# The feed-forward's second product as single matmuls in the bank of the sums, the other pieces at new steps, and spike counting on GpSimd

### What does this kernel compute?

```python
def sliding_window_softmax(scores):          # WIN = 128, causal mask, blocks of keys
    m = max(sc, axis=-1)
    e = exp(sc - m)                          # 0 where masked
    return e / sum(e, axis=-1)
q, k, v = (heads(h @ W.T + b) for W, b in ...)
attn_scores = einsum('bhqd,bhkd->bhqk', q, k) / sqrt(16)
attn_scores = sliding_window_softmax(attn_scores)
attn_probs = softmax(attn_scores, axis=-1)   # over all keys
x = x + ga * (attn_out @ Wo.T + bo)

h = layernorm(x) * (1 + cb) + sb
g = square(relu(h @ W_fc.T))                 # 1024 channels
y = g @ W_proj.T                             # 256 channels: the second product
for _ in range(5):
    mem = 0.9 * mem + y - (mem > 1)
    count += (mem > 1)
x = x + gb * count / 5
```

### What was edited?

F2 is no longer a piece. Its 8 matmuls for each 128 tokens are issued one by one ("quanta") at four places of a step, by the table QUANTA, into columns 256 to 511 of the bank of the sums, spread over steps 22 to 45 counted from the first step of the 36 that the item's back half had before; the last ten of them fall into the next 36 steps, as do F1 12 to 15. The other pieces stand at new steps in two tables, FRONT and BACK, and the loop runs to step 288 + 54 in place of 288 + 40. TensorE issues products(n-7) ahead of sum_unit(n-1). ScalarE takes the second exponential of a unit as one instruction in place of two, and evacuates each finished sum of quanta. For all items but the last, GpSimd counts the spikes, with five comparisons and four additions per chunk; for the last one VectorE does it as before. The residual input x_res is loaded in four parts, each when its chunk of the item before is finished, and the diagonal mask of the scores is formed by the other operand order. GpSimd's split of the inverses uses r_p as its scratch in place of r_h, and BH and BT use rows of m_sb in place of acc.

```diff
-LAST = NUNIT + 40
+LAST = NUNIT + 54
...
-PLACES = {
-    (0, 0): ("T1", 0), (0, 1): ("T1", 1), (1, 0): ("T1", 2), (1, 1): ("T1", 3),
-    (2, 0): ("QK", 0), (3, 0): ("QK", 1), (4, 0): ("QK", 2), (5, 0): ("QK", 3), (6, 0): ("QK", 4), (7, 0): ("QK", 5), (7, 1): ("V", 0),
-    (8, 0): ("AT", 0), (8, 1): ("AT", 1), (9, 0): ("AT", 2), (9, 1): ("AT", 3),
-    (10, 0): ("O", 0), (10, 1): ("O", 1), (11, 0): ("O", 2), (11, 1): ("O", 3),
-    (12, 0): ("QK", 6), (12, 1): ("V", 1), (13, 0): ("QK", 7), (14, 0): ("V", 2), (15, 0): ("V", 3),
-    (16, 0): ("BH", 0), (17, 0): ("T2", 0), (17, 1): ("T2", 1), (20, 1): ("BT", 0), (22, 1): ("T2", 2), (23, 1): ("T2", 3),
-    (18, 0): ("F1", 0), (18, 1): ("F1", 1), (19, 0): ("F1", 2), (19, 1): ("F1", 3), (20, 0): ("F2", 0), (21, 0): ("F2", 1),
-    (22, 0): ("F1", 4), (23, 0): ("F1", 5), (24, 0): ("F1", 6), (24, 1): ("F1", 7), (25, 0): ("F2", 2), (26, 0): ("F2", 3),
-    (27, 0): ("F1", 8), (27, 1): ("F1", 9), (28, 0): ("F1", 10), (28, 1): ("F1", 11), (29, 0): ("F2", 4), (30, 0): ("F2", 5),
-    (31, 0): ("F1", 12), (32, 0): ("F1", 13), (33, 0): ("F1", 14), (33, 1): ("F1", 15), (34, 0): ("F2", 6), (35, 0): ("F2", 7),
-}
-FRONT = ("T1", "QK", "V", "BH", "BT")
+FRONT = {(2, 1): ('T1', 0), (1, 0): ('T1', 1), (1, 1): ('T1', 2), (5, 0): ('T1', 3), (3, 1): ('QK', 0), (5, 1): ('QK', 1), (6, 0): ('QK', 2), (13, 0): ('QK', 3), (15, 0): ('QK', 4), (16, 1): ('QK', 5), (17, 0): ('QK', 6), (15, 1): ('V', 0), (19, 1): ('QK', 7), (24, 0): ('V', 1), (21, 1): ('V', 2), (29, 0): ('V', 3), (30, 0): ('BH', 0), (31, 0): ('BT', 0)}
+BACK = {(8, 0): ('AT', 0), (8, 1): ('AT', 1), (9, 0): ('AT', 2), (12, 0): ('AT', 3), (10, 0): ('O', 0), (11, 0): ('O', 1), (12, 1): ('O', 2), (14, 0): ('O', 3), (18, 0): ('T2', 0), (18, 1): ('T2', 1), (20, 1): ('T2', 2), (24, 1): ('T2', 3), (19, 0): ('F1', 0), (20, 0): ('F1', 1), (21, 0): ('F1', 2), (23, 0): ('F1', 3), (26, 1): ('F1', 4), (27, 0): ('F1', 5), (27, 1): ('F1', 6), (28, 0): ('F1', 7), (32, 0): ('F1', 8), (32, 1): ('F1', 9), (33, 0): ('F1', 10), (35, 0): ('F1', 11), (38, 0): ('F1', 12), (39, 0): ('F1', 13), (40, 0): ('F1', 14), (40, 1): ('F1', 15)}
+
+
+
+QUANTA = {22: (3, 1, 0, 0), 23: (0, 0, 1, 1), 25: (1, 0, 2, 0), 26: (0, 2, 3, 0), 28: (0, 1, 0, 1), 29: (1, 1, 1, 2), 31: (2, 1, 1, 2), 32: (1, 0, 1, 0), 34: (1, 1, 1, 0), 35: (0, 1, 1, 2), 37: (1, 1, 0, 1), 38: (2, 0, 3, 0), 41: (1, 2, 0, 2), 43: (2, 2, 0, 0), 44: (1, 0, 1, 1), 36: (0, 0, 0, 1), 42: (0, 0, 2, 0), 30: (0, 0, 1, 0), 24: (0, 0, 1, 1), 45: (0, 0, 0, 1), 40: (1, 0, 0, 0)}
...
+def backs(n):
+
+    b = n // PERIOD
+    return [(r, n - PERIOD * (r + 1)) for r in (b - 2, b - 1) if 0 <= r < B]
+
+
 def placed(n):
 
-    if n < 0 or n >= LAST:
-        return [None, None]
+    out = [None, None]
     b, at = divmod(n, PERIOD)
-    if b == 0:
-        return [FIRST.get((at, k)) for k in range(2)]
-    out = []
     for k in range(2):
-        piece = PLACES.get((at, k))
-        if piece:
-            r = b + 1 if piece[0] in FRONT else b - 1
-            piece = (piece[0], r, piece[1]) if r < B else None
-        out.append(piece)
+        if b == 0 and (at, k) in FIRST:
+            out[k] = FIRST[at, k]
+        if 1 <= b < B - 1 and (at, k) in FRONT:
+            kind, no = FRONT[at, k]
+            out[k] = kind, b + 1, no
+        for r, q in backs(n):
+            if (q, k) in BACK:
+                assert out[k] is None
+                kind, no = BACK[q, k]
+                out[k] = kind, r, no
     return out
+
+
+def quanta(n):
+
+    out = [[], [], [], []]
+    for r, q in backs(n):
+        at = sum(sum(QUANTA[k]) for k in QUANTA if k < q)
+        for place, count in enumerate(QUANTA.get(q, ())):
+            for no in range(at, at + count):
+                out[place].append((r, no // (2 * NF), no // NF % 2, no % NF))
+            at += count
+    return out
+
+
+def sums_ended(n, place):
+
+    return [(r, c, i) for r, c, i, k in quanta(n)[place] if k == NF - 1]
+
+
+CHUNK_END = [max(q for q in QUANTA if sum(sum(QUANTA[k]) for k in QUANTA if k < q) < 2 * NF * (c + 1)) for c in range(4)]
+LN2_AT = {13: (0, 1), 14: (2, 3, 4, 5), 15: (6, 7)}
...
+        def counted(r, c):
+
+            return (2 * STEPS - 1) * (4 * r + c) if r < B - 1 else (2 * STEPS - 1) * 4 * r + STEPS * c
...
                 for r, q in backs(n):
                     if q == 4:
                         if r:
-                            sp.wait_ge(fin, 8 * r)
+                            sp.wait_ge(o_evac, 4 * r)
                         else:
                             sp.wait_ge(gates_stored, 16)
-                        sp.dma_start(x_res[:, :, :], x_rows[:, r, :, :]).then_inc(back_in, 16)
-                        sp.dma_start(gates[:, :, :], gate_rows[r:r + 1, :, :].to_broadcast([P, 2, D])).then_inc(back_in, 16)
+                        sp.dma_start(gates[:, 0, :], gate_rows[r:r + 1, 0, :].to_broadcast([P, D])).then_inc(gate_in[0], 16)
+                    if q == max(4, CHUNK_END[3] + 4 - PERIOD):
+                        if r:
+                            sp.wait_ge(fin, 8 * r)
+                        sp.dma_start(gates[:, 1, :], gate_rows[r:r + 1, 1, :].to_broadcast([P, D])).then_inc(gate_in[1], 16)
                     for c in range(4):
+                        if q == max(4, CHUNK_END[c] + 4 - PERIOD):
+                            if r:
+                                sp.wait_ge(fin, 8 * (r - 1) + 2 * c + 2)
+                            sp.dma_start(x_res[:, 2 * c:2 * c + 2, :], x_rows[:, r, 2 * c:2 * c + 2, :]).then_inc(res_in[c], 16)
                         if q == CHUNK_END[c] + 4:
                             sp.wait_ge(fin, 8 * r + 2 * c + 2)
                             sp.dma_start(o_rows[:, r, 2 * c:2 * c + 2, :], acc[:, :].rearrange("p (t d) -> p t d", t=2)).then_inc(out_stored, 16)
...
-                elif kind == "F2":
-                    c, i = divmod(n, 2)
-                    for f in range(NF):
-                        if i == 0 and f % 2 == 0:
-                            pe.wait_ge(squared, 16 * r + 4 * c + f // 2 + 1)
-                        mm = pe.matmul(ps[:, 0:D], gT[:, f, P * i:P * i + P], w_proj[:, f, :], start=(f == 0), stop=(f == NF - 1))
                 mm.then_inc(piece_ready, 1)
+
+            def quantum(n, r, c, i, f):
+
+                if n % TRI == 0 or n > NUNIT:
+                    pe.wait_ge(r_newton, 2 * (min(n, NUNIT) // TRI - 1) + 1)
+                if f == 0 and (r or c or i):
+                    pe.wait_ge(back_evac, 8 * r + 2 * c + i)
+                if i == 0 and f % 2 == 0:
+                    pe.wait_ge(squared, 16 * r + 4 * c + f // 2 + 1)
+                mm = pe.matmul(sums[:, HALF:HALF + D], gT[:, f, P * i:P * i + P], w_proj[:, f, :],
+                               start=(n > NUNIT and f == 0), stop=(f == NF - 1), skip_group_check=True)
+                if f == NF - 1:
+                    mm.then_inc(back_sum, 1)
...
-                        mm = pe.matmul(slot[:, c:c + P], id_b[:, :], mask_t[:, :], start=False, stop=True, skip_group_check=True)
+                        mm = pe.matmul(slot[:, c:c + P], mask_q[:, :], id_b[:, :], start=False, stop=True, skip_group_check=True)
...
             def sum_unit(m):
                 pe.wait_ge(e1_done, QH * (m + 1))
                 if m % TRI == 0 and m:
                     pe.wait_ge(r_newton, 2 * (m // TRI - 1) + 1)
+                if BACK_ENDED[m + 1]:
+                    pe.wait_ge(back_evac, BACK_ENDED[m + 1])
...
-                pe.wait_ge(e2_done, 2 * (m + 1))
+                pe.wait_ge(e2_done, m + 1)
...
                 first, second = placed(n)
+                single = quanta(n)
                 tiles = tiles_of(n)
                 places = {0: (), 1: (3,), 2: (0, 1), 3: (0, 1, 3), 4: (0, 1, 2, 3)}[len(tiles)]
                 at = {place: tile for place, tile in zip(places, tiles)}
+                if 0 <= n - LAG_P < NUNIT:
+                    products(n - LAG_P)
                 if 0 <= n - 1 < NUNIT:
                     sum_unit(n - 1)
-                if 0 <= n - LAG_P < NUNIT:
-                    products(n - LAG_P)
                 if 0 <= n - LAG_R < NUNIT:
                     one_over_sums(n - LAG_R, 0)
                     one_over_sums(n - LAG_R, 1)
...
                 if first and not mixed(n):
                     piece(first)
+                for item in single[0]:
+                    quantum(n, *item)
...
                 if turned_out(n) is not None:
                     outputs(turned_out(n))
+                for item in single[3]:
+                    quantum(n, *item)
...
-                elif kind == "F2":
-                    c, i = divmod(n, 2)
-                    if r or c:
-                        act.wait_ge(lif, STEPS * (4 * r + c))
-                    act.activation(n1[:, D * i:D * i + D], ps[:, 0:D], ACT.Copy, scale=-1.0).then_inc(piece_evac, 1)
+
+            def take_sum(r, c, i):
+
+                act.wait_ge(back_sum, 8 * r + 2 * c + i + 1)
```

(150 more changed lines are left out.)

8 lines of the change are left out of this document (1 added, 7 removed).

### What did one profiled run look like?

One profiled execution on the slowest core, in us unless ns is written; L12 is line 12 of the kernel. 1 busy time (PEld: TensorE's weight loads), 2 busy tenths in 40 slices (PEclk: granted clock), 3 DMA queues, 4 the chain that ended last, 5 costly groups with the idle time before them and its releaser, 6 DMA issues.

```text
span 2551.1 us, 46605 instructions
## 1 busy us (share of the span) xinstructions
PE 2268.9 (89%) x19196; PEld 1266.0 (50%) x19196; DVE 1778.0 (70%) x2173; ACT 1566.2 (61%) x2450; POOL 876.6 (34%) x868
## 2 busy tenths in 40 slices
PE   4788889999899998999999998999989998889878
PEld 2434344555455554455544654455545555446537
DVE  4677886777866677876767777667777667777442
ACT  1377676665766567665666657666576656665632
POOL 1243134332533335322443225423253232232324
PEclk8999999999999999999999999999999999999979
DMA  6223122110321114011131013211032111110000
GB/s 187 77 65 106 28 65 85 53 49 12 101 76 28 49 36 127 28 43 36 49 110 53 24 30 93 65 53 49 12 114 63 28 36 32 53 28 7 6 28 17
DMA packets 112241, 140.21 MB, mean 55 GB/s; under 512 B 7912, under 2 KB 83848, under 8 KB 112032
## 3 DMA queue, kind: packets, MB, share of 16 engines
q1 hardware_dynamic: 112032, 137.22, 18.7%
HBM read 74.26 MB, written 58.74 MB: 52 GB/s over the span
## 4 chain that ended last, share of the span: by engine, by line
PE 70%; DVE 15%; ACT 10%; issue 3%; DMA 1%; POOL 0%; SPq 0%; ACTq 0%; POOLq 0%; DVEq 0%
PE sums L610 10%; PE score L555 9%; PE score L562 9%; PE pv L620 8%; PE score L597 8%; DVE negmax L909 7%; PE ring L575 6%; ACT e L805 5%; PE score L508 4%; PE score L525 4%; DVE e L926 4%; PE ring L651 3%; PE score L600 2%; DVE acc L971 1%; ACT qk_f L766 1%
## 5 line engine op out<-in xcount | busy, mean ns | idle before, releaser
L805 ACT ACTIVATE e<-score 128x512 f32<-128x512 f32 x1152 | 673.9, 596 | 343.9 <-PE score L600 206.2
L926 DVE TENSOR_TENSOR e<-ring,e 128x1024 f32<-128x1024 f32 x576 | 680.2, 1222 | 233.5 <-PE ring L651 233.2
L909 DVE TENSOR_REDUCE negmax<-ring 128x8 f32<-128x1024 f32 x512 | 607.3, 1219 | 194.4 <-PE ring L578 193.9
L810 ACT ACTIVATE e<-e 128x1024 f32<-128x1024 f32 x576 | 585.2, 1049 | 6.5 <-DVE e L926 6.1
L597 PE MATMUL score<-q_st,k_st 112*128 112x512 bf16 (+3 forms) x1536 | 462.4, 331 | 107.9 <-ACT qk_p L767 29.1
L575 PE MATMUL ring<-k_st,q_st 96*128 96x512 bf16 (+3 forms) x1536 | 374.7, 329 | 68.0 <-DVE negmax L909 24.0
L1155 POOL TENSOR_SCALAR r_h<-r_b,ab 128x256 bf16<-128x256 f32 x96 | 90.8, 946 | 892.0 <-DVE r_b L932 892.0
L610 PE MATMUL sums<-e,d_ones 128*32 128x256 f32 x4608 | 312.2, 389 | 23.5 <-ACT e L805 17.9
L620 PE MATMUL pv<-e,v 128*17 128x512 f32 (+3 forms) x3072 | 311.4, 494 | 2.9 <-ACT e L810 2.8
L597 PEld LDWEIGHTS score<-q_st,k_st 112*128 112x128 bf16 x1536 | 147.9, 97 | 321.5 <-issue 132.5
L555 PE MATMUL score<-hT,w_fc 128*128 128x256 f32 x1024 | 248.4, 387 | 4.6 <-ACT e L805 3.2
(11 more groups left out here) (123 smaller groups left out, 2521.8 us busy)
## 6 DMA issues: line engine op xcount, KB each, us to landing
q_st<-q_parts SPq DMA_DIRECT2D x32, 768.0 KB, 5.9
k_st<-k_parts SPq DMA_DIRECT2D x32, 768.0 KB, 8.6
q_parts<-qk_p SPq DMA_DIRECT2D x32, 384.0 KB, 2.6
k_parts<-qk_p SPq DMA_DIRECT2D x30, 384.0 KB, 2.6
x_in<-in_x SPq DMA_DIRECT2D x8, 1024.0 KB, 5.5
q_parts<-qk_p SPq DMA_DIRECT2D x32, 256.0 KB, 2.9
x_res<-in_x SPq DMA_DIRECT2D x8, 1024.0 KB, 6.1
out<-acc SPq DMA_DIRECT2D x32, 256.0 KB, 2.2
```

The costliest lines, as they stand in the source:

```text
L805: act.activation(e[:, n % ES, hh, :], score[SCORE_SLOT["st", n, hh][0]][:, :], ACT.Exp, scale=DK ** -0.5).then_inc(e1_done, 1)
L810: act.activation(v, v, ACT.Exp).then_inc(e2_done, 1)
L909: dve.tensor_reduce(negmax[:, hh, 8 * t:8 * t + 8], slot[:, :].rearrange("p (a n) -> p a n", n=P), AX_X, ALU.max, negate=True).then_inc(ri ...
L926: dve.tensor_tensor(v, ring[no % 2][:, :].rearrange("p (i n) -> p i n", i=2), v, ALU.mult).then_inc(ring_free, 1)
```

### How fast was the old version?

| | before |
|---|---|
| median of 3 runs | 2550.83 us (2547.81 to 2559.81) |
| the profiled execution, its own time | 2552.97 us |
| its span in the trace | 2551.1 us |
| TensorE matmul busy | 2268.9 us, 89% |
| VectorE busy | 1778.0 us, 70% |
| ScalarE busy | 1566.2 us, 61% |
| GpSimd busy | 876.6 us, 34% |
| mean granted TensorE clock | 0.981 |
| chain that ended last, by engine | PE 70%, DVE 15%, ACT 10%, issue 3% |

### Did it help?

Faster: a run takes 4.0% less time than it did.

The changed kernel takes 2449.06 us (2446.64 to 2451.08) beside 2549.32 us before on the same chip: a ratio of 0.9598, 95% interval 0.957 to 0.9626. That is 4.0% faster. The profiled execution took 2446.64 us with a span of 2444.8 us.

A forecast was written before the change was run, and what follows sets the result against it. The prediction took TensorE to bound the loop, with 165 us of idle time to win. It summed 2551 - 50 (idle) - 12 (work leaving the loop) + 12 (tail) to about 2501 us and predicted 2500 us, range 2445 to 2560 us.

The forecast's parts named there:

- The idle time that is filled: Loop, 340 to 2380 us: of TensorE's 165 us of idle time, 50 us are won by waits removed or filled.
- 14.4 us for the copy of the second product: Loop: a score group's wait for the F2 evacuation, 14.4 us, ends because the bank is no longer shared.
- part of 18.3 us behind the maxima: Loop: part of TensorE's 18.3 us wait goes, as VectorE loses 84 of 95.6 us of spike counting.
- TensorE's busy time barely changes: Loop: the second product's 1024 matmuls, 381 ns each, stay and only move, so TensorE's 1874.6 us busy hardly change.
- What left the loop: Item 6: 25 matmuls (9.5 us) and four F1 pieces (6 us) move behind the last unit; 12 us leave the loop.
- GpSimd and VectorE: Loop: GpSimd gets 28 spike chunks of about 10 us, 270 us in all, and has room; VectorE loses 84 us.
- The way to a slower kernel: Loop: GpSimd's bursts delay its other work and VectorE, 3 us per chunk return, about 2585 us; chance of slower 0.18.
- The tail: After the loop: item 6's last spikes, finish and x_res reload delay the last item's residual sum, 12 us more.
- The sum: Whole kernel: 2551 - 50 - 12 + 12, about 2501 us; chance of faster by over 0.5% 0.70.

### Why the forecast had the direction right and half of the size

In this part the loop is the stretch from the first to the last exponential of the first softmax (2336.5 us before, 2192.2 us after), a step one of its 288 parts, a period 36 steps, and the tail what follows the loop; half clock is time at a granted clock of 0.5, the level of 1.2 GHz.

**The main cause.** 2500 us were forecast, 2% less than before, and 2449 us were measured, 4% less. The kernel became faster because TensorE's short waits for ScalarE and VectorE were filled, above all with the second feed-forward product, issued one matmul at a time in place of eight in a row. With everything else changed and only these matmuls gathered into blocks of eight at nearly the same steps, the kernel took 2537.3 us in place of 2449.1 us, 88 of the 100 us of the gain (at most 21 of them by more time at half clock). In that run the 13 steps of a period that lost 41 matmuls (18 us of TensorE's time) were only 7.3 us shorter, so some 10 us of them had cost nothing where they stood. With the new places and the spreading, but without the three other parts on the engines (products ahead of the sums, the second exponential in one instruction, spikes on GpSimd), the kernel took 2489.4 us, a ratio of 0.9761.

**The idle time that is filled: the step that failed.** The forecast named TensorE as the bound of the loop and its 165 us of idle time between 340 and 2380 us as all there was to win, and put the share won at 50 us. Idle time over the whole loop fell by 88.5 us (209.1 to 120.6), and by 80 us if the 165 us are set beside the 86 us between 340 and 2290 us in the changed kernel. I had added up the waits that the change removes by name (14.4 us for the copy of the second product, part of 18.3 us behind the maxima), and gave too little to those that it fills without removing their cause. These were most of it. The largest in the kernel before, between 340 and 2380 us (engine, line, who ended the wait: us in total, times, longest):

```profile
PE score L597 <- ACT qk_p L767: 24.6, 42, 0.7
PE score L597 <- ACT e L805: 21.6, 56, 0.6
PE score L597 <- ACT m_sb L797: 21.0, 27, 1.1
...
PE ring L651 <- DVE negmax L909: 14.6, 32, 0.7
...
PE sums L610 <- ACT e L805: 10.3, 15, 0.7
...
PE score L587 <- ACT qk_p L767: 6.5, 6, 1.1
```

Added up by what they waited for, with the smaller rows: 31.1 us in 48 pauses for ScalarE's copies of the QK pieces, 21.0 us in 27 for its copy of the turned maxima, 29.2 us in 93 for its first exponential ahead of scores and pieces, 10.3 us in 15 for the same ahead of the sums, and 33 us in 76 for VectorE's maxima. They are 0.3 to 0.8 us each on average, about the length of a matmul of 0.43 us. Between 340 and 2290 us the changed kernel waited 15.3, 6.2, 22 and 0 us for ScalarE and 6.7 us for the maxima; new in this stretch are 12.7 us for their split.

**The run-out of the pipeline: not counted.** The forecast said that TensorE's busy time barely changes; in the loop it fell by 55 us, 18 us of it with work that left the loop. The rest is that each pause costs more than its idle time. A record of 256 columns lasts 0.38 us, and in a dense row the next starts 0.22 us later, so at a pause 0.16 us of busy time pass in which nothing follows. The loop had 541 pauses and has 307: 37 us that the profile books as busy. The Trainium skill, TensorE: Matmul & The Clock Gate, Step-by-step: what each phase is for, gives the reason: the drain of a matmul overlaps the fill of the next, which an isolated one cannot have. The trace agrees, with 0.38 beside 0.22 us. With both, the loop got back 125 us where 50 were forecast.

**What left the loop: nearly right, by a wrong price.** The forecast moved 25 matmuls of the second product and four pieces of the first feed-forward product of item 6 behind the last unit, 15.5 us, of which it let 12 count. By the trace 84 records of 0.22 us left the loop, 18 us. I took the row's count of 1024 for matmuls, but a matmul in float32 is two records of 0.22 us, 0.43 us together, and not one of 0.381.

**GpSimd and VectorE: right in size, small in effect.** A chunk's spikes were put at 10 us on GpSimd and take 1.5 + 4 x 1.49 + 4 x 1.16 = 12.1 us. The way to a slower kernel that the forecast named was that they hold up the loop. Of this the waits show 4.0 us, TensorE's for GpSimd's squares between 340 and 2290 us. On balance the move helped: with the spikes back on VectorE the loop was 31 us longer, not shorter (at most 7 us of it by half clock), so the freed VectorE was worth more there than the part of 18.3 us that the forecast gave it. But most of it was paid back in the tail, 21 us. The whole kernel is 8 us slower with the spikes back on VectorE (2457.0 us), which is at the edge of what the times can tell.

**The tail: direction right, size under half.** The forecast put 12 us there for item 6's last spikes ahead of the reload of x_res, and let 3.5 of the 15.5 us of moved matmuls show. The tail grew by 39.9 us, from 118.2 to 158.1. With the spikes on VectorE it was 136.9 us, so GpSimd's counting is 21 us of that, and 19 us are left. With GpSimd's counting but all pieces at their old steps the tail was 121.7 us. So both parts come from the late steps of item 6's back half, which put its last work behind the last unit; how much of the 19 us is the 18 us of moved matmuls was not traced. The chain that ended last shows the first of the two in the changed kernel (start, us, what):

```profile
2344.68 1.23 POOL x_res L1203
2345.91 1.47 POOL below L1219
2347.45 1.17 POOL acc L1221
2348.69 1.49 POOL below L1219
2350.26 1.15 POOL acc L1221
2351.41 1.22 POOL x_res L1203
...
2359.09 3.73 DMA x_res<-in_x
2362.86 0.09 issue
2362.96 1.27 POOL x_res L1203
```

GpSimd's additions of the last item's residual stand in turn with the spikes of item 6, and the last one waits for a load that could not begin before these were finished. The stretch around it leaves TensorE nearly empty, busy for 1.06 of 20 us, and at 0.52 of the clock (us; then busy us of TensorE, its weight loads, VectorE, ScalarE and GpSimd; granted clock, DMA share, GB/s):

```profile
2350.00:2370.00 20.00, 1.06 (x5) 1.09 (x6) 4.43 (x21) 0.51 (x2) 11.72 (x11) 0.52 0.10 33
```

**The sum.** 50 + 12 - 12 us were forecast; it is 125 + 18 - 40 us, and 2 us ahead of the loop, which is the difference of the two traced executions (106 us) to within 1 us. The two errors have opposite signs, and that of the loop is nearly three times the other, so a part of it was hidden by luck.

**How the parts combine.** Old places and blocks of eight with all other parts changed took 2554.2 us, a ratio of 1.0008 (at most 1% better without its extra time at half clock). The new places with the spreading, and without the three other parts, gave 2.4%. Two parts help on top of them: products ahead of the sums (35 us slower when undone) and spikes on GpSimd (8 us). The effects overlap, as 88, 35 and 8 us are more than the 100 us of the gain. At the old places the bank of the sums and these parts removed 40 us of TensorE's waits between 340 and 2290 us, and 39 us came back at other waits for ScalarE's first exponential and for VectorE; why all of it came back is open. The steps of the other pieces were not changed apart from the spreading; the nearest comparison is blocks of eight at the old steps (2554.2 us) and at the new ones (2537.3 us), 17 us, in which the steps of the blocks differ too. Not tried: the operand order of the mask, and single matmuls in another bank.

### What carries over to other kernels?

When one engine is the bound and its idle time is made of many pauses of half a microsecond behind two-deep buffers, look for work with no near deadline, cut it to the size of the pauses, and let it write where no other work waits for the buffer (here the free half of the bank of the sums); price the gain by the number of pauses that can go times idle time and run-out, not by the waits that the change removes by name. How many will go remains an estimate; here it was 234 of 541. A long block of matmuls between two score groups can be worth breaking up even when its own engine never stops in it: here it left without work the engines that TensorE waits for afterwards. Then look at the end: work that is pushed one period later must still be done after the last period, and on an engine that the last item's chain needs.

### What did the runs show of the hardware that was not expected?

The granted clock in the loop fell to 0.5 for stretches of mostly 3.4 us, in the runs with the second product in blocks of eight in the bank of the sums mostly at the same steps of each item. In these three runs it fell more often: 69 to 93 us of the loop at half clock, 28 us in the changed kernel. Blocks of eight alone do not bring it about, as the kernel before has them too and has 28 us. One such stretch in the run with the old places, and the 8 us ahead of it:

```profile
1188.00:1196.00 8.00, 5.31 (x36) 4.13 (x35) 3.96 (x4) 1.70 (x4) 7.50 (x7) 1.00 0.00 1
1196.10:1199.50 3.40, 3.40 (x24) 1.17 (x25) 1.23 (x1) 2.40 (x2) 1.16 (x1) 0.50 0.23 77
```

TensorE was busy 5.31 of 8 us, waited 2.7 us, and was at 1.2 GHz when it was full again. In this run step 7 of a period took 12.59 us in the three periods with such a stretch and 10.91 us in the three without, so one costs 1.7 us. Waits in the loop can thus cost a third time, after idle time and run-out; which waits bring the clock down was not tested.
